# A fused graph-attention front: eight buffers for the a rows, products in PSUM, first comparisons on ScalarE in the front

**Trace summary.** One profiled execution on the slowest core, in us unless ns is written; L12 is line 12 of the kernel. 1 busy time (PEld: TensorE's weight loads), 2 busy tenths in 40 slices (PEclk: granted clock), 3 DMA queues, 4 the chain that ended last, 5 costly groups with the idle time before them and its releaser, 6 DMA issues. The chain is left out here.

```text
span 1714.0 us, 48236 instructions; the slowest of 8 cores (1691.5 to 1714.0 us)
## 1 busy us (share of the span) xinstructions
PE 1573.1 (92%) x20802; PEld 1257.2 (73%) x20802; DVE 1513.8 (88%) x2320; ACT 1339.5 (78%) x2028; POOL 236.9 (14%) x218
## 2 busy tenths in 40 slices
PE   5996799999999999999999999878898949999996
PEld 2342799999999999999999999863444414555554
DVE  3899899999999999999999999976768758899854
ACT  1355999999999999999999999842222219999995
POOL 3643101001001001010010000012534220100010
PEclk9999899999999999999999999989999969999999
DMA  8250712814516318128146131148999884332200
GB/s 244 29 37 1 63 30 34 75 30 45 63 26 61 47 30 73 33 33 76 30 44 64 27 78 27 24 71 197 202 186 205 162 163 119 91 91 71 70 2 25
DMA packets 140533, 127.65 MB, mean 74 GB/s; under 512 B 53080, under 2 KB 114144, under 8 KB 137888
## 3 DMA queue, kind: packets, MB, share of 16 engines
q1 hardware_dynamic: 96912, 101.48, 26.6%
q0 software_dynamic: 42240, 23.07, 18.1%
q10 hardware_dynamic: 1168, 0.02, 0.0%
HBM read 156.84 MB, written 28.52 MB: 108 GB/s over the span
## 5 line engine op out<-in xcount | busy, mean ns | idle before, releaser
L740 PE MATMUL g_acc<-l_vals,g_step 128*128 128x130 f16 x8192 | 947.6, 218 | 27.9 <-DVE g_neg L616 27.9
L577 ACT ACTIVATE g_step<-l_arow,l_steep 128x512 fp8e5<-128x512 f32 x1520 | 937.1, 708 | 16.0 <-PE g_acc L740 15.1
L740 PE MATMUL g_acc<-l_vals,g_neg 128*128 128x130 f16 x8192 | 947.5, 221 | 0.0
L740 PEld LDWEIGHTS g_acc<-l_vals,g_step 128*128 128x128 fp8e4 x8192 | 803.5, 98 | 30.4 <-DVE g_neg L616 27.5
L740 PEld LDWEIGHTS g_acc<-l_vals,g_neg 128*128 128x128 fp8e4 x8192 | 782.5, 96 | 0.0
L596 DVE TENSOR_SCALAR g_step<-l_arow,l_a_j 128x512 fp8e5<-128x512 f32 x528 | 234.6, 486 | 0.3 <-PEq L133 0.3
L1500 DVE CUSTOM_DVE_ANT_0 m_junk<-m_rough,n_rows 128x1024 bf16<-128x1024 f32 x111 | 135.8, 1224 | 36.4 <-PE m_rough L1348 34.7
L607 DVE TENSOR_TENSOR g_step<-g_step,k_shared 128x1024 uint32<-128x1024 uint32 x128 | 155.7, 1216 | 5.4 <-ACT g_step L577 4.3
L607 DVE TENSOR_TENSOR g_step<-g_step,l_strip 128x1024 uint32<-128x1024 uint32 x128 | 155.7, 1216 | 1.5 <-DVE k_shared L669 0.2
L616 DVE TENSOR_TENSOR g_neg<-g_step,l_strip 128x1024 uint32<-128x1024 uint32 x128 | 155.4, 1214 | 0.0
L616 DVE TENSOR_TENSOR g_neg<-g_step,k_shared 128x1024 uint32<-128x1024 uint32 x128 | 155.4, 1214 | 0.0
(11 more groups left out here) (234 smaller groups left out, 1661.0 us busy)
## 6 DMA issues: line engine op xcount, KB each, us to landing
l_arow<-scr_a_i SPq DMA_DIRECT2D x64, 256.0 KB, 4.7
scr_v<-p_vv SPq DMA_DIRECT2D x8, 1032.0 KB, 13.3
m_v<-scr_v SPq DMA_DIRECT2D x8, 1032.0 KB, 8.7
k_shared<-adjT POOLq DMA_DIRECT2D x32, 256.0 KB, 14.7
l_strip<-adjT POOLq DMA_DIRECT2D x32, 256.0 KB, 22.3
scr_y<-g_num SPq DMA_DIRECT2D x64, 128.0 KB, 3.2
p_nums<-scr_y SPq DMA_DIRECT2D x7, 1024.0 KB, 16.9
p_xs<-x SPq DMA_DIRECT2D x7, 1024.0 KB, 21.8
```

Of the source, the lines that this page charges most:

```text
L577: ins = nc.scalar.activation(step[:, n % RING, t, :], arow[:, b, :], ACT.Sigmoid, scale=STEEP, bias=k.steep[:, h, OCT * j + t:OCT * j + t ...
L740: mm = pe.matmul(acc[:, b, it, lo:hi], edges[:, n % RING, t, rows], k.vals[:, OCT * j + t, h, lo:hi], start=j == 0 and t == 0 and lo == 0, ...
```

**Old kernel.**

| what | value |
|---|---|
| median of the timed runs | 1720.98 us |
| profiled execution, its time / span on the slowest core | 1715.78 us / 1714.0 us |
| PE, DVE, ACT, POOL busy over the span | 92%, 88%, 78%, 14% |
| first pass over x | about 21 to 67 us |
| tiles and tables | about 68 to 173 us |
| attention of layer 0 begins | 173.6 us (ACT), 180.7 us (PE) |

**Computes.**

```python
wh = (x @ weight).reshape(n, 8, 64)                 # n = 4096, x is 4096 x 512
awh_i = (wh * linear_i).sum(axis=2)
awh_j = (wh * linear_j).sum(axis=2)
e = leaky_relu(awh_i[:, None, :] + awh_j[None, :, :], 0.2)
e = e + ((1.0 - adj) * NEG_INF)[:, :, None]
a = softmax(e, axis=1)
x = layernorm(x + einsum('ijh,jhf->ihf', a, wh).reshape(n, 512))
# then layer 1: masked multi-head attention on x with Wks, Wqs, Wvs, Wo,
# x = layernorm(x + attention(x))
```

**Patch.** The front's `aT` gets one buffer for each of the 8 chunks, and ScalarE's waits for the buffers go. `prod` in SBUF goes: a product is kept in one of three PSUM banks, those that the first pass used (`prod_of`), so a multiply waits for the subtraction three products back, where it was four. The scratch of GpSimd's sums moves to two other buffers. ScalarE makes the 8 comparisons of the attention's group 0 in the front, one behind each of the last 8 tiles, into `first_step`, which becomes the ring's first slot; the attention's own loops begin their comparisons with group 1 (VectorE made 3 of those 8 before). The Sigmoid on `ones` at the front's end goes. The lines that only follow the renaming of the ring's slots are left out.

```diff
@@ -143,20 +144,20 @@
         x = [room[:, at:at + XC] for at in x_at] + [room_2[:, c * XC:(c + 1) * XC] for c in range(IN_ROOM_2)]
         x = [chunk.rearrange("p (k n) -> p k n", k=KB) for chunk in x]
         wT, w_abs = (room[:, n * KB * D:(n + 1) * KB * D].rearrange("p (k n) -> p k n", k=KB) for n in range(2))
-        aT = room[0:2 * H, 2 * KB * D:2 * KB * D + 2 * CW].rearrange("p (b n) -> p b n", b=2)
+        aT = room[0:2 * H, 2 * KB * D:2 * KB * D + C * CW].rearrange("p (b n) -> p b n", b=C)
 
         w_at, wide_at = x_at[0] - KB * D, x_at[0] - KB * D - 2 * KB * P
         w = room[:, w_at:w_at + KB * D].rearrange("p (k n) -> p k n", k=KB)
         x_wide = room[:, wide_at:w_at].rearrange("p (z k n) -> p z k n", z=2, k=KB)
         MEAN_AT, ROWS_AT = WBUF + 2, WBUF + 4
-        assert 2 * KB * D + 2 * CW <= wide_at and (MEAN_AT + 1) * H * VG <= wide_at
+        assert 2 * KB * D + C * CW <= wide_at and (MEAN_AT + 1) * H * VG <= wide_at
         vals = k.vals[:].rearrange("p t h (z v) -> p t h z v", z=2)
 
         w_hi = s.sb("w_hi", [P, KB, D], F16)
         w_lo = s.sb("w_lo", [P, KB, D], F16)
         x_hi = s.sb("x_hi", [P, WBUF, KB, P], F16)
         x_lo = s.sb("x_lo", [P, WBUF, KB, P], F16)
-        prod = s.sb("prod", [P, 2, 2, D], F32)
+        odd_fewer = s.sb("odd_fewer", [P, KB, CW // 2], F32)
         lin = s.sb("lin", [P, 2, KB], F32)
         fold = s.sb("fold", [P, KB, 2 * H], F32)
         w2 = s.sb("w2", [P, KB, 2 * H], F32)
@@ -174,6 +175,7 @@
         vg = s.sb("vg", [P, 2, NT, H], F32)
         inv = s.sb("inv", [P, 1], F32)
         shift = vg[:, 0]
+        even_fewer = k.first_step[:].rearrange("p t i -> p (t i)").bitcast(F32).rearrange("p (k n) -> p k n", k=KB)
 
         ps_wh = s.ps("ps_wh", [P, WBUF, D], F32)
         ps_a = s.ps("ps_a", [P, 2, CW], F32)
@@ -191,14 +193,18 @@
             s.sem(n) for n in ("diag_ready", "wide_ready", "spread_done", "bound_done", "mean_done"))
         x_high, x_low = s.sem("x_high"), s.sem("x_low")
         exped, ready, wh_done, mult, high, low = (s.sem(n) for n in ("exped", "ready", "wh_done", "mult", "high", "low"))
-        strip_in = s.sem("strip_in")
+        strip_in, steep_made = s.sem("strip_in"), s.sem("steep_made")
         block = ctx.enter_context(nc.Block())
         xT_v = xT.rearrange("(k p) n -> p k n", p=P)
         strip_v = adjT.rearrange("(g t p) i -> p g t i", p=P, g=C)
 
         def fewer(c):
 
-            return prod[:, c % 2].rearrange("p z d -> p (z d)").rearrange("p (k n) -> p k n", k=KB)
+            return odd_fewer[:] if c % 2 else even_fewer
+
+        def prod_of(t, z):
+
+            return (ps_a[:, 0], ps_a[:, 1], ps_aT[:, 0])[(2 * t + z) % 3].rearrange("p (h f) -> p h f", f=F)
 
         def tile_of_x(t):
             return x[t // TC][:, :, t % TC * P:(t % TC + 1) * P]
@@ -218,15 +224,14 @@
                 load_x(c)
             for c in range(C):
                 sp.wait_ge(aT_copied, c + 1)
-                sp.dma_start(scr.a_i[:, c * CW:(c + 1) * CW], aT[0:H, c % 2, :]).then_inc(a_out[c % 2], 16)
+                sp.dma_start(scr.a_i[:, c * CW:(c + 1) * CW], aT[0:H, c, :]).then_inc(a_out[min(c, 1)], 16)
 
             sp.wait_ge(a_out[0], 16)
             for h in range(2):
                 sp.dma_start(k.arow[:, h], scr.a_i[h, 0:CW].partition_broadcast(P)).then_inc(k.rows_in[h], 16)
             for h in range(2):
                 sp.wait_ge(k.rows_in[h], 16)
-            for b in range(2):
-                sp.wait_ge(a_out[b], 16 * C // 2)
+            sp.wait_ge(a_out[1], 16 * (C - 1))
 
         @block.gpsimd
         def _(pool):
@@ -273,7 +278,7 @@
                 if c >= 2:
                     pe.wait_ge(a_copied, c - 1)
                 for t in range(TC):
-                    mm = pe.transpose(ps_a[:, b, t * 2 * H:(t + 1) * 2 * H], aT[:, b, t * P:(t + 1) * P], k.identf[0:2 * H, 0:2 * H])
+                    mm = pe.transpose(ps_a[:, b, t * 2 * H:(t + 1) * 2 * H], aT[:, c, t * P:(t + 1) * P], k.identf[0:2 * H, 0:2 * H])
                 mm.then_inc(a_done, 1)
 
             def project(t):
@@ -346,7 +351,7 @@
 
             def top_of(c):
                 dve.wait_ge(aT_copied, c + 1)
-                nc.vector.tensor_reduce(chunk_topT[:, c:c + 1], aT[:, c % 2, :], X, ALU.max).then_inc(top_done, 1)
+                nc.vector.tensor_reduce(chunk_topT[:, c:c + 1], aT[:, c, :], X, ALU.max).then_inc(top_done, 1)
 
             for c in range(C):
                 dve.wait_ge(x_in[c], 16)
@@ -383,21 +388,20 @@
             dve.wait_ge(exped, 2)
             link(nc.vector.tensor_scalar(vf[:], vf[:], VSCALE, None, ALU.mult))
             link(nc.vector.tensor_scalar(vg[:], vf[:], inv[:, 0:1], 1.0 / WSCALE, ALU.mult, ALU.mult))
-            for b in range(2):
-                dve.wait_ge(a_out[b], 16 * C // 2)
+            dve.wait_ge(a_out[0], 16)
+            dve.wait_ge(a_out[1], 16 * (C - 1))
 
             def lower_table(t, z):
                 dve.wait_ge(high, 2 * t + z + 1)
-                nc.vector.tensor_tensor(vals[:, t, :, z, F + 1:2 * F + 1], prod[:, t % 2, z].rearrange("p (h f) -> p h f", f=F),
+                nc.vector.tensor_tensor(vals[:, t, :, z, F + 1:2 * F + 1], prod_of(t, z),
                                         vals[:, t, :, z, 0:F], ALU.subtract).then_inc(low, 1)
 
             for t in range(NT):
-                b = t % 2
                 dve.wait_ge(wh_done, t + 1)
                 for z in range(2):
-                    if t >= 2:
-                        dve.wait_ge(low, 2 * (t - 2) + z + 1)
-                    nc.vector.tensor_tensor(prod[:, b, z].rearrange("p (h f) -> p h f", f=F),
+                    if 2 * t + z >= 3:
+                        dve.wait_ge(low, 2 * t + z - 2)
+                    nc.vector.tensor_tensor(prod_of(t, z),
                                             ps_wh[:, t % WBUF, :].rearrange("p (h f) -> p h f", f=F),
                                             vg[:, z, t:t + 1, :].rearrange("p a h -> p h a").to_broadcast([P, H, F]),
                                             ALU.mult).then_inc(mult, 1)
@@ -405,7 +409,7 @@
                         lower_table(t - 1, z)
 
                 if t == 0:
-                    nc.vector.tensor_scalar(k.steep[:], k.a_j[:].rearrange("p t h -> p h t"), STEEP, None, ALU.mult)
+                    nc.vector.tensor_scalar(k.steep[:], k.a_j[:].rearrange("p t h -> p h t"), STEEP, None, ALU.mult).then_inc(steep_made, 1)
                 if t == ROWS_AT:
 
                     link(nc.vector.tensor_tensor(t1[:], aij[:, :, 0:H], m_j, ALU.add))
@@ -441,11 +445,7 @@
             for c in range(C):
                 b = c % 2
                 act.wait_ge(aT_done, c + 1)
-                if c >= 2:
-                    act.wait_ge(a_out[b], 16 * (c // 2))
-                    act.wait_ge(top_done, c - 1)
-                    act.wait_ge(a_done, c - 1)
-                nc.scalar.copy(aT[:, b, :], ps_aT[0:2 * H, b, :]).then_inc(aT_copied, 1)
+                nc.scalar.copy(aT[:, c, :], ps_aT[0:2 * H, b, :]).then_inc(aT_copied, 1)
                 if c > 0:
                     copy_a(c - 1)
                 if c == 1:
@@ -463,13 +463,20 @@
                     raise_x(t + WBUF)
                 for z in range(2):
                     act.wait_ge(mult, 2 * t + z + 1)
-                    nc.scalar.copy(vals[:, t, :, z, 0:F], prod[:, t % 2, z].rearrange("p (h f) -> p h f", f=F)).then_inc(high, 1)
+                    nc.scalar.copy(vals[:, t, :, z, 0:F], prod_of(t, z)).then_inc(high, 1)
                 if t == ROWS_AT:
                     act.wait_ge(ready, 2)
                     nc.scalar.activation(k.row_factors[:, :, :, 0], t1[:], ACT.Exp)
                     nc.scalar.activation(k.row_factors[:, :, :, 1], t2[:], ACT.Exp)
-
-            nc.scalar.activation(t1[:, 0, :], k.ones[:, 0:H], ACT.Sigmoid)
+                if t >= NT - OCT:
+
+                    if t == NT - OCT:
+                        act.wait_ge(summed, C)
+                        act.wait_ge(k.rows_in[0], 16)
+                        act.wait_ge(steep_made, 1)
+                    at = t - (NT - OCT)
+                    nc.scalar.activation(k.first_step[:, at, :], k.arow[:, 0, :], ACT.Sigmoid, scale=STEEP,
+                                         bias=k.steep[:, 0, at:at + 1], saturate=False)
 
 
 def gat(nc, k, x, adjT, Wqs, scr):
@@ -565,7 +572,8 @@
 
         @block.scalar
         def _(act):
-            for n in range(U * OCTS):
+            act.sem_inc(act_stepped, 1)
+            for n in range(1, U * OCTS):
                 u, j = n // OCTS, n % OCTS
                 h, b = u % H, u % 2
                 if j == 0:
@@ -574,7 +582,7 @@
                     act.wait_ge(multiplied, n - RING + 1)
                 for t in range(OCT):
                     if t not in on_vector(n):
-                        ins = nc.scalar.activation(step[:, n % RING, t, :], arow[:, b, :], ACT.Sigmoid, scale=STEEP,
```

(24 more changed lines are left out.)

**Predicted.** The change acts on the front, with VectorE setting the products' end; the attention behind is bound by TensorE, VectorE and ScalarE together. Savings 10 + 8 + 4 = 22 us, so 1721 - 22 = 1699 us, range 1687 to 1713 us.

**Outcome.** The kernel now needs 1.1% less time.

The changed kernel took 1704.11 us (median of 4 runs), the kernel before 1728.83 us in its 4 runs. The ratio is 0.9892, 95% interval 0.9854 to 0.9931: about 1.1% faster, or 18.6 us at 1721 us (12 to 25 us by the interval). That is less than 2% either way. One run on each side, 1765.81 us before and 1725.92 us after, was in the slower state in which some cores show a lower granted clock, and the ratio is taken without them.

A forecast was written before the change was run, and what follows sets the result against it.

The forecast's parts named there:

- A shift of the front's end goes through to the end of the program: Attention behind the front: bound by TensorE, VectorE and ScalarE together, so an earlier front end shortens the whole program equally.
- First pass: Front's first pass: eight buffers remove ScalarE's 12.94 us wait for a store queued behind loads of x; about 10 us saved.
- Products: Front's product stage, set by VectorE: 15 us saved on subtractions, about 8 us lost to three slots; net about 8 us.
- a cap: Product stage: TensorE, busy without gaps from 80 to 110 us, also limits the saving; no size given.
- The first half: Product stage: with products in PSUM, subtractions stay at 0.68 us instead of 922 ns; 64 x 0.24 = 15 us saved.
- The second half: Product stage: three slots make each multiply wait for the subtraction just ahead; about 0.12 us x 64 = 8 us lost.
- Attention's start: VectorE's first mask operation no longer comes 3.2 us after ScalarE's first comparison: 3 us saved, plus about 1 us.
- the table load: Attention's start: about 1 us more saved for ScalarE's table load.
- The risk named for slower: ScalarE reloads tables around each comparison and every multiply pays 0.3 us or more: 1730 us; slower by over 2%: 0.02.

**Why the prediction was right in direction and range, and what it mis-sized.**

**The main cause.** The change is 1.1% faster (ratio 0.9892, 18.6 us) because the front hands over to the attention 16.3 us earlier (TensorE's first attention matmul at 163.7 us instead of 180.0 us, means of eight cores), and the largest part, 8.0 us, is a wait in the first pass over x: ScalarE couldn't reuse one of two buffers for the a rows until a 16 KB store had landed, and that store stood in SyncE's queue behind the loads of x. With one buffer for each of the eight chunks and nothing else changed, the first multiply came 8.5 us earlier and the kernel's ratio was 0.990 (0.9857 to 0.9943); with two buffers again and the rest of the change kept, it came 8.5 us later than in the change and the ratio was 0.995 (0.9907 to 0.9994). The rest of the 16.3 us is 4.7 us of a shorter product stage and 3.6 us of a shorter start of the attention. The remaining 2 us or so are within the interval of the measured time.

**The forecast.** 1699 us, 22 us less, in a range of 1687 to 1713 us; measured 1704.11 us. Direction and range held. The sum had three terms, 10 us for the first pass, 8 us for the products and 4 us for the attention's start, and each was too large: 8.0, 4.7 and 3.6 us.

**A shift of the front's end goes through to the end of the program: right.** The attention keeps its pace (956 us from first to last matmul on core 0 in both kernels), and over the eight cores the mean span fell by 14.5 us where its first matmul came 16.3 us earlier, with spans that differ by about 20 us between the cores.

**First pass, 10 us forecast, 8.0 us measured.** The forecast was that ScalarE's third copy waited for a store behind the loads of x, and that eight buffers end this. That was right. The size was read on one core, and there it holds: on core 0 the first multiply came 10.7 us earlier (71.41 to 60.75 us). TensorE's idle time of 9.1 us went, and so did 1.7 us by which its next eight matmuls had run longer (5.28 us where the same eight took 3.61 us otherwise); timeline of core 0 before the change:

```profile
45.58 5.28 PE L267 MATMUL a_ps_aT<-l_vals,a_w 128*16 128x512 f32 x8
```

Over the eight cores the wait had been 9.3 to 12.9 us, longest on core 0, and after the change their first multiplies spread from 59.95 to 65.69 us: on seven of them TensorE now waits 1.35 to 3.02 us for VectorE late in this pass, where before it waited 0.3 us. Timeline of core 7 after the change:

```profile
31.13 2.34 POOL L252 TENSOR_TENSOR a_odd_fewer<-l_vals 128x1024 f32<-128x1024 f32 x1
...
31.46 4.16 DVE L364 SCALAR_TENSOR_TENSOR a_w_lo<-l_vals,a_w_hi 128x2048 f16<-128x2048 f32 x1 [0.60 <-ACT a_w_hi L454]
...
33.55 3.20 POOL L254 TENSOR_TENSOR a_odd_fewer<-a_odd_fewer 128x512 f32<-128x512 f32 x1
...
53.82 6.41 PE L314 MATMUL a_ps_aT<-l_vals 128*128 128x512 f32 x8 [3.02 <-DVE l_vals L368]
```

VectorE's split of the weight, two sources in SBUF, took 4.16 us where it takes 2.29 us undisturbed (core 2): it began under a GpSimd instruction that ran until 33.47 us and ended at 35.62 us, and GpSimd's next, 1.27 us undisturbed, took 3.20 us and ended 1.1 us after it. TensorE then waited 3.02 us for VectorE, and its next eight matmuls took 6.41 us where on core 0 they took 3.70 us: the granted clock from 53 to 58 us was 0.50 (the 1.2 GHz level) on core 7, after that wait, and 1.00 (the 2.4 GHz level) on core 0, where TensorE had waited 1.45 us. Cores 1 and 7, where this happened, began the products last.

**Products, 8 us forecast, 4.7 us measured: the term that missed.** The prediction counted 15 us saved on subtractions in PSUM and 8 us lost because each multiply waits for the subtraction just ahead of it. Already this leaves 7 us and not the 8 us that went into the sum, and TensorE's pace, which it named as a cap, was given no time. The first half was right: the subtraction's mean fell from 922 to 682 ns, and with three slots back in SBUF it rose to 1022 ns and the product stage from 97.2 to 115.9 us. There a subtraction that began 0.05 us after a GpSimd instruction of 1.14 us took 1.65 us. The Trainium skill, SBUF — State Buffer, section Who interferes with whom, has it as an exclusive lock: a VectorE instruction with two SBUF inputs contends with a GpSimd instruction that reads SBUF, one with at most one SBUF input (outside some faster modes) doesn't, and the order of issue decides who waits. The trace agrees: that subtraction ended 0.56 us after GpSimd's instruction, and with the product in PSUM all 64 on core 0 took 0.68 or 0.69 us. The second half was too small. A multiply that waits starts 0.04 us after the subtraction's end, 0.72 us after its start, against 0.60 us where they overlap: 0.12 us, as forecast. But at the first product of each tile it is 0.79 us, 0.19 us lost, in a place where two waits stand before the instruction. That the second wait costs these 0.07 us is likely, but was not tried by itself; with a fourth slot the same two stand there and the interval is 0.60 us. Mean 0.155 us x 61 = 9.5 us. VectorE also waited 3.8 us for TensorE instead of 1.9 us, as it now reaches TensorE's tiles sooner: that is the cap. The saving was 64 x 0.24 = 15.4 us, and 15.4 - 9.5 - 1.9 = 4.0 us, near the measured 4.7 us. So the term that was mis-sized is the lost one: 11.4 us, not 8 us. That the slots are the cost is shown by a fourth PSUM bank from the sixteenth product on: pairs 1.20 us apart instead of 1.32 or 1.39 us, the product stage 90.4 us instead of 97.2 us.

**Attention's start, 4 us forecast, 3.6 us measured.** The forecast was 3 us, as VectorE's first mask operation no longer stands behind ScalarE's first comparison, and 1 us for the table load. The comparisons did go under the tiles, and the time from the last subtraction to the first attention matmul fell from 7.40 to 3.83 us. The extra 1 us for the table load was wrong: before, ScalarE loaded that table while VectorE was still at its last subtractions, so the load was never on the path; timeline of core 0 before the change:

```profile
171.37 1.28 ACT L472 ACT_TABLE_LOAD   x1
...
172.01 1.29 DVE L391 TENSOR_TENSOR l_vals<-a_prod,l_vals 128x512 f16<-128x512 f32 x2
```

Moved among the tiles it costs something. With the comparisons alone the product stage grew by 1.2 us, and the ratio was 0.9997 (0.9959 to 1.0035), so this part by itself can't be told from nothing by time.

**The risk named for slower.** It was that copies and Sigmoid reload their tables around each comparison, and that every multiply pays 0.3 us or more for its wait. The wait cost 0.12 or 0.19 us, and the tables are not reloaded; timeline of core 0 after the change:

```profile
133.36 1.28 ACT L478 ACT_TABLE_LOAD   x1
...
134.66 0.72 ACT L478 ACTIVATE l_first_step<-l_arow,l_steep 128x512 fp8e5<-128x512 f32 x1
135.28 0.60 ACT L439 CAST a_x_hi<-l_strip 128x512 f16<-128x512 f32 x1
```

One load, then comparisons and copies in turn without another. The Trainium skill, ScalarE: Activation LUTs, section Table sets: the hidden batching unit, says that cheap functions such as copy are in every set; the trace agrees.

**What stays open.** The eight buffers alone gave a ratio of 0.990, 17 us at 1721 us, but moved the front by only 8.5 us, and the interval ends at 9.8 us. More than half of the excess goes with the clocks in the runs compared: in each of the eight runs of the kernel before that this ratio rests on, some core had a mean granted clock of 0.96 or less, but in only two of the nine with eight buffers. The cores of these runs that had 0.963 or more took 1708.0 us before and 1696.2 us with eight buffers on average, 11.8 us less. Whether the last 3 us are more than noise is open. Nor does a run here show why four cores ran the product stage at a granted clock of 0.81 when the products alone were moved to PSUM.

**What to carry to other kernels.**

A wait for a buffer whose release is a small store can be as long as all the loads ahead of it in the queue: look where the store stands, and give it a buffer of its own if the room is idle. When operands move to another memory, count the slots too: a ring one short makes each instruction wait for the one just ahead, and here that took back more than half of what the move had saved. Work that goes under another stage is free only if the engine that it goes to has slack at every step, and a table load can be the longest of them: here 1.28 us amid steps of 0.6 to 0.7 us, with 1.2 of the 3.6 us saved given back.

**What the runs showed of the hardware beyond what was expected.**

- With its product in SBUF and three slots, the subtraction's mean rose to 1022 ns, above the 922 ns of four slots. On core 0, 27 of the 64 subtractions are stretched either way, but with three slots 18 of them take 1.6 to 1.7 us, with four only 2. A subtraction of 1.65 us started 0.05 us behind GpSimd's instruction and so met it in full; that this timing between the two is what raises the mean was not tried by itself.
- The granted clock was 0.81 for nearly the whole product stage on some cores, though TensorE showed no gap from 100 to 160 us in the kernel with PSUM products alone (cores 0, 1, 4, 5; 436 ns a matmul instead of 379), and on cores 2 and 3 with three SBUF slots. It was 0.81 in each 10 us from 80 to 170 us on core 0 with PSUM products alone, so it is no mean of stretches at the levels of 1.2 and 2.4 GHz (0.50 and 1.00), but lies between them throughout. It made the product stage 11 us and 4 us longer there; the other cores of the same runs had 1.00 over that stretch.
- A VectorE multiply from PSUM to PSUM took 0.70 us, to SBUF 0.68 us; ScalarE's rounding copy took 0.59 us from PSUM, 0.62 us from SBUF.
